# Layer 0's feed-forward: three projection units moved across the seam between the product stage and the output stage

### What is the reference?

```python
def act_qdq(x):
    qmax = 2.0 ** (ACT_BITS - 1) - 1.0          # ACT_BITS = 16
    scale = jnp.maximum(jnp.max(jnp.abs(x)) / qmax, 1e-12)
    return jnp.clip(jnp.round(x / scale), -qmax - 1.0, qmax) * scale
...
x = act_qdq(x)
up = act_qdq(x @ lpbq_dequant(w_up).T)
gate = act_qdq(x @ lpbq_dequant(w_gate).T)
sig = fixed_qdq_u16(jax.nn.sigmoid(gate))
gate = act_qdq(gate * sig)
o = act_qdq(gate * up)
return o @ lpbq_dequant(w_down).T
```

### What was edited?

The four tiles `ps_u` are allocated once for the product and the output stage. At the product stage's end TensorE projects the output stage's units 0, 1 and 2 into tiles 0, 1 and 2, each once `up_max` has read what was there; the output stage then projects units 3 to 47 only, and ScalarE waits for the first three on a semaphore of their own. The 20 idle matmuls become 12 after the last `up_max` and 12 after the last but one product. The waits for the ring's stores leave the product stage's end and the output stage's start; each of the output stage's first five loads waits for the stores of its own slot.

```diff
+AHEAD_UNITS = 3
...
 def phase_q4_product(k, wu):
...
-        ps_u = [ph.ps(f"ps_u{i}", [P, UW]) for i in range(BANKS)]
+        ps_u = k.ps_u
...
-        k.last_stored, k.last_count = prod_stored[(STREAM - 1) % RING], 16 * ((STREAM - 1) // RING + 1)
-        ph.sems.remove(k.last_stored)
+        k.all_stored = [(s, 16 * ((STREAM - 1 - i) // RING + 1)) for i, s in enumerate(prod_stored)]
+        for s in prod_stored:
+            ph.sems.remove(s)
...
-                for i in range(RING):
-                    if i != (STREAM - 1) % RING:
-                        sp.wait_ge(prod_stored[i], 16 * ((STREAM - 1 - i) // RING + 1))
...
                     project_unit(nc, ps_u[t % BANKS], wu, xT[c], u).then_inc(u_done, 1)
+                for t in range(AHEAD_UNITS):
+                    pe.wait_ge(u_read, LAST + t + 1 - BANKS)
+                    project_unit(nc, ps_u[t], wu, xT[0], t).then_inc(k.ahead_done, 1)
                 pe.wait_ge(u_read, LAST)
+                keep_busy(k, ps_u[AHEAD_UNITS][:, 0:512], 12)
                 pe.wait_ge(prod_ready, LAST - 1)
-                keep_busy(k, ps_u[0][:, 0:512], 20)
+                keep_busy(k, ps_u[AHEAD_UNITS][:, 0:512], 12)
...
 def phase_q4_output(k, wu):
...
-        ps_u = [ph.ps(f"ps_u{i}", [P, UW]) for i in range(BANKS)]
+        ps_u = k.ps_u
...
-        units_stored, units_count = k.last_stored, k.last_count
+        units_stored = k.all_stored
...
-        ph.sems.append(units_stored)
+        ph.sems += [s for s, _ in units_stored] + [k.ahead_done]
...
                     if at >= RING:
                         sp.wait_ge(o_max, stream_unit(at - RING) + 1)
+                    else:
+                        sp.wait_ge(*units_stored[at])
...
-                sp.wait_ge(units_stored, units_count)
...
-                for t in range(LAST):
+                for t in range(AHEAD_UNITS, LAST):
                     c, u = divmod(t, HQ4)
                     wait(pe, uq_ready, t + 1 - BANKS)
                     project_unit(nc, ps_u[t % BANKS], wu, xT[c], u).then_inc(u_done, 1)
...
-                    act.wait_ge(u_done, t + 1)
+                    if t < AHEAD_UNITS:
+                        act.wait_ge(k.ahead_done, AHEAD_UNITS)
+                    else:
+                        act.wait_ge(u_done, t + 1 - AHEAD_UNITS)
...
 def layer0(k, a):
...
-            phase_q4_product(k, wuT)
-            phase_q4_output(k, wuT)
+            with ExitStack() as banks:
+                k.ps_u = [banks.enter_context(nc.psum_tensor(f"ps_u{i}", [P, UW], F32)) for i in range(4)]
+                k.ahead_done = nc.alloc_semaphore("units_ahead_done")
+                phase_q4_product(k, wuT)
+                phase_q4_output(k, wuT)
```

### What did one profiled run look like?

The page is one execution under the profiler, slowest core; times in us unless marked ns, Lnnn a source line. Parts: engine busy times, 40 slices in busy tenths (PEclk is TensorE's granted clock), DMA queues, the critical chain, the costliest instruction groups (busy, mean ns, idle before and its releaser), DMA issues. The chain is left out here.

```text
span 1607.0 us, 27040 instructions; the slowest of 8 cores (1592.5 to 1607.0 us)
## 1 busy us (share of the span) xinstructions
PE 1398.5 (87%) x9740; PEld 936.9 (58%) x9740; DVE 1220.7 (76%) x2207; ACT 998.5 (62%) x1768; POOL 485.6 (30%) x613
## 2 busy tenths in 40 slices
PE   8899897999999879979996599896986799777798
PEld 5777775455444334448885488774434587535455
DVE  4999987799799979965556478786997866684653
ACT  4777674777577868879746677775863343265331
POOL 4777662000000000001213057785473073301000
PEclk9999999999999989989995599998997899898899
DMA  6542221333445646675526479992600000000000
GB/s 200 150 140 68 66 75 58 135 154 122 140 158 173 193 146 183 189 243 169 179 85 212 144 175 189 184 195 54 228 0 27 14 15 2 1 1 21 7 1 27
DMA packets 90710, 181.82 MB, mean 113 GB/s; under 512 B 11218, under 2 KB 47954, under 8 KB 89554
## 3 DMA queue, kind: packets, MB, share of 16 engines
q1 hardware_dynamic: 90578, 180.10, 39.4%
HBM read 115.62 MB, written 64.36 MB: 112 GB/s over the span
## 5 line engine op out<-in xcount | busy, mean ns | idle before, releaser
L1141 PE MATMUL q4b_ps_u<-X,wuT_high 128*128 128x512 f16 x384 | 115.8, 383 | 4.5 <-PEq L72 2.3
L1141 PE MATMUL q4c_ps_u<-X,wuT_high 128*128 128x512 f16 x384 | 114.2, 379 | 1.0 <-PEq L72 1.0
L1141 PE MATMUL q4a_ps_g<-X,wgT_high 128*128 128x512 f16 x384 | 114.4, 380 | 0.0
L2268 ACT ACTIVATE mlstm_E<-mlstm_ps_a 128x512 f32<-128x512 f32 x96 | 57.2, 596 | 30.8 <-PE mlstm_ps_a L2203 16.1
L1141 PE MATMUL q4b_ps_u<-X,wuT_low 128*128 128x512 f16 x192 | 73.3, 382 | 0.0
L1141 PE MATMUL q4a_ps_g<-X,wgT_low 128*128 128x512 f16 x192 | 72.8, 379 | 0.0
L1141 PE MATMUL q4c_ps_u<-X,wuT_low 128*128 128x512 f16 x192 | 72.8, 379 | 0.0
L1141 PEld LDWEIGHTS q4b_ps_u<-X,wuT_high 128*128 128x128 f16 x384 | 36.1, 98 | 55.9 <-DVE umax L1396 11.9
L2347 DVE TENSOR_TENSOR mlstm_C<-mlstm_ps_qk,mlstm_E 128x512 f32<-128x512 f32 x96 | 65.1, 681 | 4.3 <-issue 2.0
L1509 ACT ACTIVATE q4c_uq<-q4c_ps_u,q_columns 128x1024 int16<-128x1024 f32 x48 | 53.5, 1114 | 19.5 <-PE q4c_ps_u L1141 19.5
L2237 PEld LDWEIGHTS mlstm_ps_h<-memory_va,mlstm_C 128*128 128x128 f32 x512 | 62.1, 192 | 5.3 <-issue 0.8
(11 more groups left out here) (714 smaller groups left out, 4508.2 us busy)
## 6 DMA issues: line engine op xcount, KB each, us to landing
memory_keys<-ctx_parts SPq DMA_DIRECT2D x64, 256.0 KB, 5.2
units<-q4a_gate SPq DMA_DIRECT2D x24, 512.0 KB, 2.6
q4b_gate<-units SPq DMA_DIRECT2D x24, 512.0 KB, 4.7
units<-q4b_gate SPq DMA_DIRECT2D x24, 512.0 KB, 5.2
q4c_prod<-units SPq DMA_DIRECT2D x24, 512.0 KB, 4.3
units<-q4c_prod SPq DMA_DIRECT2D x24, 512.0 KB, 5.2
q4d_o<-units SPq DMA_DIRECT2D x24, 512.0 KB, 7.3
memory_va<-in_ctxN SPq DMA_DIRECT2D x32, 260.0 KB, 7.0
```

Of the source, the lines that this page charges most:

```text
L1141: mm = nc.tensor.matmul(out[:, b * TB:(b + 1) * TB], weights[:, h * H0 + j * P:h * H0 + (j + 1) * P], xp[:, (part * DH + h) * TB:(part * D ...
L2268: s_.activation(E[at % ERING][:, :], ps_a[at % 2][:, :], ACT.Exp).then_inc(e_ready, 1)
```

### How fast was the old version?

| | us |
|---|---|
| time, median of 3 runs | 1611.4 |
| lowest and highest run | 1605.47, 1622.08 |
| the profiled execution's own time | 1608.79 |
| its span on the slowest core (core 1) | 1607.0 |
| spans of the eight cores | 1592.5 to 1607.0 |

### Faster or slower?

Change in run time: -0.43%.

| | before | after |
|---|---|---|
| median of 20 runs each, us | 1610.51 | 1604.07 |
| ratio of the runs, 95% interval | | 0.9957 [0.994, 0.9973] |
| the profiled execution: slowest core's span, us | 1607.0 | 1602.2 |

The ratio is 6.9 us less, with an interval of 4.3 to 9.7 us (1610.5 times the distance from 1). The forecast was 9.1 us less. Both lie in that interval, so the times alone cannot tell a sum that is right from one that is a third too large. The traces can: each profile has eight cores, and the stretch in question is the same work on each.

The account below looks back on a forecast made before the run. The prediction took TensorE to bound the output stage and VectorE the product stage's tail. Three units moved, 7.7 us, plus a shorter seam, 3.5, minus a wait, 2.1, gave 9.1 us less: 1602.3 us, range 1595 to 1608.

Parts of the forecast that it names:

- The seam: Between product and output stage: 12 idle matmuls at full clock replace 20 slowed ones, so the output stage starts 3.5 us sooner.
- The three units taken out of TensorE's stream: Output stage: three units of 2.57 us move into the product stage's tail, delaying nothing there; 7.7 us less.
- TensorE's wait until ScalarE has read unit 0: Output stage's start: TensorE finishes unit 3 after 2.57 us, then waits until 4.7 us; 2.1 us given back.
- VectorE uses up the lead after some 18 units, so TensorE sets the end again: Output stage: VectorE, faster by 0.25 us a unit, catches up after some 18 units; TensorE then bounds the stage's end.
- The way to the other side: Output stage: denser work halves the granted clock for 40 us, costing 20 us, about 1622 us; slower by over 1%: 0.02.

### Why was the prediction right about the time and too large in its sum?

**The main cause of the outcome.** The change makes the stretch from the end of the product stage to the start of the down stage 5.6 us shorter (135.19 to 129.58 us, mean of eight cores), and the time 0.43% [0.27%, 0.60%] less. It comes from two places: 3.45 us from the seam between the stages, where TensorE's idle matmuls no longer outlast VectorE's work, and 2.15 us from the output stage. The output stage alone would have given 5.7 us (130.36 to 124.69 with the store issued ahead of the load in both kernels), but 3.5 of them went to waits for loads. Half of the units pass through a ring of five tiles between SBUF and DRAM; SyncE, which issues its loads and stores, issued each store behind a load that had to wait for the landing of the store before. With the store moved ahead of the load in the changed kernel these waits are gone on all eight cores and the stretch is 125.70 us.

**The number and luck.** The forecast was 1602.3 us and the median 1604.07, inside the range of 1595 to 1608. That range admits anything from 3.4 to 16.4 us less than the 1611.4 us it started from, so it would also have held with most of the sum's terms wrong. The forecast gain was 9.1 us; measured were 6.9 by the ratio of the times and 5.6 in the stretch. The starting time was 0.9 us above the later median of 1610.51, which hid a part of the miss.

**The seam: right.** The prediction said that the 20 idle matmuls (matmuls without use that keep the clock up), slowed by a lowered clock, ended 3.7 us after VectorE and held the barrier, and that the seam would be 3.5 us shorter. It was 3.45 us shorter in the mean (4.46 to 1.01). The clock behaved as said: from 558 to 570 us the granted clock went from 0.74 to 1.00, as TensorE was no longer idle there. The 0.74 is that of the tail ahead of the 20 matmuls; while they ran, from 570 to 577 us, it was 0.71. The Trainium skill, page "TensorE: Matmul & The Clock Gate", Part 1, states that an idle array is cut to 1.2 GHz and runs at 2.4 GHz when busy; this trace agrees, with twelve 512-column matmuls in 2.76 us after the busy tail (0.23 us each) against twenty in 6.34 us after the idle one (0.32 us each).

**The three units taken out of TensorE's stream, 7.7 us, less TensorE's wait until ScalarE has read unit 0, 2.1 us: right for TensorE.** TensorE's last matmul came 124.48 us after the stage's start before and 118.91 us on seven of the eight cores after: 5.57 us, where 5.6 was forecast. The wait was 2.03 us.

**"VectorE uses up the lead after some 18 units, so TensorE sets the end again": the second half of this step failed.** The first half held: with the store ahead of the load ScalarE waits for TensorE 31 times, so for every unit from the 18th on. But in the changed kernel itself the end was set on seven of eight cores by neither of them but by the stream of the ring. The prediction weighed TensorE, ScalarE and VectorE and never SyncE's order of issue; it gave these waits no term, and they took 3.5 of the sum's 9.1 us. The profiled core of the kernel before shows why it did not matter there and does now: the last streamed unit was wanted by ScalarE 123.05 us after the stage's start and was there at 123.54, a wait of 0.49 us. After, it was wanted at 117.94 and was there at 121.45: the demand moved ahead by 5.1 us and the stream by 2.1, so ScalarE waited 3.51 us. Over 18 loads the stream took 102.1 us before and 101.0 after, so 5.6 to 5.7 us for each streamed unit: the landing of a store, 5.2 us in the median, and 0.4 us to issue the load ahead of the next. At TensorE's pace one is wanted every 5.14 us (two units of 2.57) in both kernels. So the stream fell behind in both; before, the ring's lead at the start was only just used up at the last unit, and after, with the end 5.6 us nearer, it ran out sooner. From TensorE's last matmul to VectorE's last operation it took 8.40 us in the mean instead of 5.10. The single wait of 0.49 us was in the trace of before, as were 18 waits of SyncE for stores, 82.2 us in all, and waits for loads of 1.5 and 3.1 us on two other cores: signs that the second limit was already reached on these cores.

A load into a slot overwrites what the store out of it still has to read, and the kernel makes it wait for that store; no run here leaves the wait out. The Trainium skill, page "DMA: Bandwidth & Descriptors", section "Two DMAs through the same engine are not ordered", says that nothing orders DMAs across the 16 DMA engines and that the issuing engine has to wait on the first one's semaphore. What was not needed is that the next store stands behind that wait. The page "Perfetto Trace Analysis" of the Trainium skill, section "DMA Instruction — HWDGE (DVE, Sync)", puts the semaphore wait in the issuing sequencer, which is free for the next instruction only after the issue. The trace agrees: in the changed kernel the third streamed product was ready at 589.82 us, but its store was issued at 595.57, 0.37 us after the load ahead of it.

**What shows that only this step failed.** With the store ahead of the load in both kernels the stretch is 134.88 us without the change and 125.70 us with it: 9.2 us, where the sum said 9.1 (3.5 at the seam and 5.7 in the output stage). Without that edit it is 5.6.

**Waits for the last stores, moved to each slot's first load.** The prediction gave them no term of their own, and rightly: with the old waits put back in the changed kernel the seam grew by 0.18 us and the stretch was 129.14 us against 129.58.

**The way to the other side did not occur.** The prediction feared that the denser work halves the clock for 40 us. It did not: the profiled core's granted clock in the output stage from 590 to 650 us stayed 1.00.

### What carries over to other kernels?

When work is taken off the engine that bounds a stage, look for the next limit in the queue that issues the DMAs too: a row of DMA waits of the issuing engine that together fill most of the stage (here 82 of 130 us) is a chain even when no compute engine waits yet. In a ring, issue the store of a finished tile ahead of the load that has to wait for an older store, so that a landing does not hold up the next store. Idle matmuls that keep the clock up belong where TensorE would be idle, and should end before the stage's last real work does; real work moved there does the same (here 1.0 us of the seam).

### What did the runs show of the hardware that I had not expected?

On core 3 of the changed kernel the granted clock fell for some microseconds just after TensorE's 2.0 us wait at the output stage's start (0.57 from 578 to 581 us), while on the profiled core, with the same wait, it stayed at 1.00 (the third number from the end, first core 3, then the profiled core):

```profile
578.00:581.00 3.00, 3.00 (x9) 1.11 (x8) 2.19 (x3) 3.00 (x4) 0.00 (x0) 0.57 0.94 295
```

```profile
578.00:581.00 3.00, 3.00 (x16) 1.36 (x14) 2.19 (x3) 3.00 (x4) 0.00 (x0) 1.00 1.00 262
```

It cost TensorE 1.68 us (its last matmul came 120.59 us after the start instead of 118.91). In the changed kernel with the old waits for the ring's stores put back three of eight cores had it. These four cores are the ones with the least waiting for loads (0 to 1.4 us) and with stages of 126.4 to 127.3 us, shorter than all others of these two kernels. On them the ring's last load was issued 114.4 to 116.1 us after the stage's start, on the others 116.4 to 119.1, so their stream was the faster one. Why a TensorE that is late by 1.7 us at the start should ease the stream was not tried and stays open.
